# Cross-attention of a small transformer: v stationary on two column tiles, probabilities normalised ahead, scores one batch ahead, and expert rows returned by token

## The edit

The probabilities are divided by their sums before they are transposed: VectorE adds up the exponentials and takes the reciprocals, GpSimd multiplies. The 16 heads are cut into 4 groups of 4, each with 3 chunks of 26 keys: 12 chunks of 104 rows per tile. The block-diagonal values (104 x 64) are the stationary operand, and the transposed probabilities of both tiles (256 columns) stream past them, with the two halves of a product's heads on two column tiles. The result comes out transposed, so the turn ahead of Wo and VectorE's division behind the product are gone, and projection and residual are done once per batch. Scores, maxima and exponentials are done one batch ahead, places one round later, and the rounds are written out instead of looped. The opening computes the values before the keys. Each dispatched row carries its token's number in a 257th column; GpSimd scatters the expert rows by token as each expert ends, rows of unused places go nowhere, and layer 1 reads its rows with one plain transfer per batch.

```diff
+TCP = 78
+HB = 4
+KC = 3
...
@@ gpsimd
+            def normalise(r, t):
+                u = 2 * r.parity + t
+                gp.wait_ge(dn.sem, dn.at(r, 2 * t + 2))
+                gp.tensor_tensor(prob[:, u, :, 0:TC], prob[:, u, :, 0:TC], rden[:, u][:, :, None].broadcast_to([P, H, TC]), ALU.mult).then_inc(nz.sem, 1)
...
             def body(r):
-                if r.shift(1).valid:
-                    keys(r.shift(1))
-                    values(r.shift(1))
+                if r.shift(2).valid:
+                    keys(r.shift(2))
                 if r.shift(-1).valid:
                     scales_of(r.shift(-1), ln2, rs2, ap2, mv2, vare2, rstd2, nmean2, nmr2)
+                if r.shift(1).valid:
+                    values(r.shift(1))
+                    normalise(r.shift(1), 0)
                 if r.shift(-2).valid:
                     scatter(r.shift(-2))
...
+                if r.shift(3).valid:
+                    scales1(r.shift(3))
+                if r.shift(1).valid:
+                    normalise(r.shift(1), 1)
+            for n in range(B + 2):
+                body(Round(0, n, B))
...
+            def give_back(r):
+                if r.shift(2).valid:
+                    keep_ids(r.shift(2))
+                gp.wait_ge(idk, r.n + 1)
+                gp.wait_ge(ye.sem, ye.at(r))
+                for t in range(CAP // P):
+                    gp.indirect_dma_start(out=ytok, out_offset=bass.IndirectOffsetOnAxis(ap=eids[:, bass.ds(r.n * 2 + t, 1)], axis=0),
+                                          in_=yex[:, r.parity, t, :], in_offset=None, bounds_check=B * TQ - 1,
+                                          oob_is_err=False).then_inc(stored[r.parity], 16)
...
-            gather(0, 5)
-            gathers = (5, 7, 9, 11, 13, 15, NT)
-            for n in range(len(gathers) - 1):
-                body3(Round(0, n, B), gathers[n:n + 2])
-            for n in range(len(gathers) - 1, B + 3):
+            for n in range(B + 3):
                 body3(Round(0, n, B))
@@ sync
+            for u in range(2):
+                sp.wait_ge(stored[u], 2 * 16 * (E // 2))
+            yv = ytok.rearrange("(b t p) d -> b p t d", t=2, p=P)
+            for n in range(B):
+                sp.dma_start(yg[:, 2 * n:2 * n + 2, :], yv[n]).then_inc(gath[n], 16)
@@ tensor
+            def attend(r):
+
                 pe.wait_ge(vb.sem, vb.at(r))
...
+                for m in range(DK):
+                    for c in range(KC):
+                        for h in (2 * m, 2 * m + 1):
+                            rows = slice(h % 2 * HB * DH, (h % 2 + 1) * HB * DH)
+                            n = h * KC + c
+                            ins = mm(ps[rows, 6, m * TQ:(m + 1) * TQ], vblk[0:KR, r.parity, n].rearrange("p h d -> p (h d)"), probT[0:KR, n], c, KC)
+                ins.then_inc(pAV.sem, 1)
...
             def body(r):
+                b, n, n2, p = r, r.shift(1), r.shift(2), r.shift(-1)
+                if n.valid:
+                    scores(n, 0)
                 if b.valid:
+                    turn(b, 0, 0)
+                    turn(b, 0, 1)
                 if p.valid:
+                    project(p)
                 if b.valid:
+                    turn(b, 0, 2)
+                if n2.valid:
+                    turn_in(n2)
+                if n.valid:
+                    scores(n, 1)
+                if b.valid:
+                    turn(b, 1, 0)
+                    turn(b, 1, 1)
+                if r.shift(-2).valid:
+                    positions(r.shift(-2))
...
+                if n2.valid:
+                    proj(n2)
                 if b.valid:
+                    turn(b, 1, 2)
                 if p.valid:
                     turn_router(p)
                 if b.valid:
+                    attend(b)
+                if p.valid:
+                    router(p)
...
@@ vector
+            def sums(r, t):
+                u = 2 * r.parity + t
+                dv.wait_ge(ex.sem, ex.at(r, t + 1))
+                dv.tensor_reduce(den[:, t], prob[:, u, :, 0:TC], AX_X, ALU.add).then_inc(dn.sem, 1)
...
+                dv.reciprocal(rden[:, u], den[:, t]).then_inc(dn.sem, 1)
...
             def body(r):
+                p, n, pp = r.shift(-1), r.shift(1), r.shift(-2)
+                if n.valid:
+                    less_max(n, 0)
+                if pp.valid:
+                    choose(pp)
+                if p.valid:
+                    residual1(p)
+                    norm2(p)
+                if n.valid:
+                    sums(n, 0)
+                    less_max(n, 1)
                 if pp.valid:
                     place(pp, True)
...
                     place(pp, False)
...
+                if r.shift(3).valid:
+                    norm1(r.shift(3))
                 if n.valid:
+                    sums(n, 1)
```

More of the change, by code:

```diff
@@ L25 @@
 SLOTS = E * CAP
+ROW = D + 1
+NOBODY = 2 * B * TQ
 I = 704
@@ L43 @@
 ORDER = (0, 1, 2, 3, 8, 9, 4, 5, 6, 7, 12, 13, 10, 11, 14, 15)
[L44 to L49, removed]
+TCP = 78
+HB = 4
+KC = 3
+KB = TCP // KC
+NH = H // HB
+NC = NH * KC
+KR = HB * KB
+NG = 3
 class Round:
@@ L351, in build, with in_bank @@
         NQ = B * TQ // NB
+        def in_bank(r):
+            return 4 if r.n < 2 else 5
         block = ctx.enter_context(nc.Block())
@@ L391, in _ @@
                 sp.dma_start(b2[:, e], a["b2"][e].partition_broadcast(P)).then_inc(ldb2[e], 16)
+            for e in range(B * TQ // (P * 4)):
+                sp.dma_start(ytok.rearrange("(e p t) d -> e p t d", p=P, t=4)[e], zeros[:, :, 0:D]).then_inc(yzeroed, 16)
             sp.wait_ge(wtail, 1)
@@ L509, in scatter, with scales1 @@
                                           oob_is_err=False).then_inc(scat[r.parity][t], 16)
-            scales_of(Round(0, 0, B), ln1, rs1, ap1, mv, vare, rstd, nmean, nmr)
+            def scales1(r):
+                scales_of(r, ln1, rs1, ap1, mv, vare, rstd, nmean, nmr)
+            for n in range(2):
+                scales1(Round(0, n, B))
+            gp.wait_ge(vpad, 16)
+            gp.memset(zerosid, NOBODY).then_inc(idset, 1)
             gp.wait_ge(ek0.sem, 4)
             keys(Round(0, 0, B))
-            scales_of(Round(0, 1, B), ln1, rs1, ap1, mv, vare, rstd, nmean, nmr)
+            scales1(Round(0, 2, B))
+            keys(Round(0, 1, B))
+            normalise(Round(0, 0, B), 0)
             gp.wait_ge(vld, 16)
[L516 to L519, removed]
             values(Round(0, 0, B))
-            gp.wait_ge(zeroed, 16 * (SLOTS * D // (P * 1024)))
+            normalise(Round(0, 0, B), 1)
             def body(r):
-                if r.shift(1).valid:
-                    keys(r.shift(1))
-                    values(r.shift(1))
+                if r.shift(2).valid:
+                    keys(r.shift(2))
                 if r.shift(-1).valid:
                     scales_of(r.shift(-1), ln2, rs2, ap2, mv2, vare2, rstd2, nmean2, nmr2)
+                if r.shift(1).valid:
+                    values(r.shift(1))
+                    normalise(r.shift(1), 0)
                 if r.shift(-2).valid:
                     scatter(r.shift(-2))
[L532 to L536, removed]
+                if r.shift(3).valid:
[4 more added lines that the diff above has]
+                body(Round(0, n, B))
             gp.wait_ge(tan.sem, 2)
@@ L544, in _, with body3 @@
             gp.dma_start(wnd, a["wd"].rearrange("(h p) i -> p h i", p=P)).then_inc(ld["wnat2"], 16)
[L546 to L555, removed]
+            gp.wait_ge(yzeroed, 16 * (B * TQ // (P * 4)))
+            for n in range(E):
+                give_back(Round(0, n, E))
+            def body3(r):
                 if r.valid:
@@ L636, in _, with k0, v0 @@
         def _(pe):
-            ring = (ps[:, 4], ps[:, 5])
             def mm(o, l, r, k, n):
                 return pe.matmul(o, l, r, start=(k == 0), stop=(k == n - 1))
-            def k0():
-                pe.wait_ge(ld["ctxT"], 16)
[L644 to L652, removed]
+            def k0(c):
+                pe.wait_ge(ld["w0k"], 16)
+                for n in range(2):
+                    cols = slice(n * B * TC // 2, (n + 1) * B * TC // 2)
+                    for k in range(DK):
+                        ins = mm(ps[:, 2 * c + n, 0:B * TC // 2], w0[:, 1, k, c * P:(c + 1) * P], ctxT[:, k, cols], k, DK)
+                    ins.then_inc(pk0.sem, 1)
+            def v0():
+                pe.wait_ge(ld["ctxT"], 16)
                 pe.wait_ge(ld["w0v"], 16)
@@ L767, in turn_out, with turn @@
-            def turn_out(r, t):
-                pe.wait_ge(nv.sem, nv.at(r, 2 * t + 2))
-                if t == 1 and r.shift(-1).valid:
-                    pe.wait_ge(eX2.sem, eX2.at(r.shift(-1)))
-                for k in range(DK):
-                    ins = pe.transpose(ps[:, 7, k * P:(k + 1) * P], ao[:, t, k * P:(k + 1) * P], ident[:])
-                ins.then_inc(pOT.sem, 1)
-            def project(r, t):
-                pe.wait_ge(eOT.sem, eOT.at(r, t + 1))
```

(156 more changed lines are left out.)

279 lines of the change are left out of this document (97 added, 182 removed).

## The program it belongs to

```python
# layer 0, attention (per batch: 256 tokens, 77 keys, 16 heads of 16)
scores = jnp.einsum('bqhd,bkhd->bhqk', Q, K) / scale
attn = jax.nn.softmax(scores, axis=-1)
out = jnp.einsum('bhqk,bkhd->bqhd', attn, V).reshape(B, T_q, D)
return out @ Wo.T
# layer 0, experts (S = 2048 tokens, E = 8, C = 256 places per expert)
idx = jnp.argmax(gates, axis=-1)
mask1 = one_hot(idx) * (locations1 < C)
dispatched = jnp.einsum('sec,sm->ecm', dispatch_mask, x)
h = jax.nn.gelu(jnp.einsum('ecm,emf->ecf', dispatched, w1) + b1[:, None, :])
expert_out = jnp.einsum('ecf,efm->ecm', h, w2) + b2[:, None, :]
out = jnp.einsum('sec,ecm->sm', combine_weights, expert_out)
```

## The kernel as it stood

| what | value |
|---|---|
| median of three runs | 495.56 us |
| lowest and highest | 495.47 and 495.81 us |
| the profiled execution's own time | 493.4 us |
| its span in the profile | 491.2 us |
| busy in the span: TensorE, VectorE, ScalarE, GpSimd | 86%, 51%, 41%, 37% |
| round of the attention, from one query projection to the next (90.44 to 108.48 us) | 18.04 us |

### Its profile

The page is one execution under the profiler, slowest core; times in us unless marked ns, Lnnn a source line. Parts: engine busy times, 40 slices in busy tenths (PEclk is TensorE's granted clock), DMA queues, the critical chain, the costliest instruction groups (busy, mean ns, idle before and its releaser), DMA issues.

```text
span 491.2 us, 7055 instructions
## 1 busy us (share of the span) xinstructions
PE 423.8 (86%) x2256; PEld 331.4 (67%) x2256; DVE 252.1 (51%) x577; ACT 203.0 (41%) x381; POOL 180.8 (37%) x284
## 2 busy tenths in 40 slices
PE   5779899999999758999999999989896999398284
PEld 3567787888889734888888888657663788233142
DVE  1244485586576433562001100347659587449876
ACT  2224565556555421511222220443522335687462
POOL 4232454454351222100000000488876575265144
PEclk9979999999999885999999999979999999689788
DMA  7399500000000002465566430221000000000013
GB/s 257 108 336 372 178 3 21 23 0 21 21 1 23 22 18 76 162 214 168 216 225 208 133 119 21 70 69 42 14 1 0 0 2 0 1 1 1 1 64 107
DMA packets 18331, 40.79 MB, mean 83 GB/s; under 512 B 2261, under 2 KB 12943, under 8 KB 16127
## 3 DMA queue, kind: packets, MB, share of 16 engines
q1 hardware_dynamic: 14239, 32.89, 19.6%
q0 software_dynamic: 1888, 5.46, 3.6%
q10 hardware_dynamic: 2176, 2.10, 1.2%
HBM read 31.57 MB, written 9.04 MB: 83 GB/s over the span
## 4 chain that ended last, share of the span: by engine, by line
PE 45%; issue 17%; DVE 14%; POOL 14%; DMA 4%; ACT 4%; SPq 1%; DVEq 0%; POOLq 0%; ACTq 0%
PE ps L640 38%; POOL rstd L482 3%; POOL wbuf L566 3%; POOL pool L552 2%; PE ps L716 2%; DMA dispatched<-pool 2%; PE ps L680 1%; DVE hmaxs L1700 1%; POOL wbuf L593 1%; PE ps L742 1%; DVE mx L1373 1%; DVE pool L1687 1%; DVE st L1356 1%; POOL nmean L477 1%; DMA ctxT<-in_ctxT 1%
## 5 line engine op out<-in xcount | busy, mean ns | idle before, releaser
L640 PE MATMUL ps<-dspT,wbuf 128*128 128x256 f32 x256 | 56.6, 379 | 0.0
L640 PE MATMUL ps<-wbuf,pool 128*128 128x256 f32 x256 | 56.4, 379 | 0.0
L1214 ACT ACTIVATE pool<-ps,b 128x256 f32<-128x256 f32 x64 | 26.8, 471 | 70.5 <-PE ps L640 70.4
L552 POOL DMA_INDIRECT pool<-expert_rows,slotg x16 | 16.2, 1009 | 103.1 <-DMA expert_rows<-pool 99.4
L640 PEld LDWEIGHTS ps<-wbuf,pool 128*128 128x128 f32 x256 | 48.6, 190 | 6.6
L640 PEld LDWEIGHTS ps<-dspT,wbuf 128*128 128x128 f32 x256 | 48.1, 190 | 6.6 <-issue 0.3
L1146 ACT ACTIVATE xn<-x,nmr,rstd 128x256 f32<-128x256 f32 (+1 forms) x64 | 35.0, 595 | 36.3 <-POOL nmr L484 36.2
L1548 DVE TENSOR_TENSOR pool<-ps,b 128x512 f32<-128x512 f32 x8 | 5.5, 692 | 83.9 <-PE ps L640 83.9
L477 POOL TENSOR_TENSOR nmean<-zeroc,mv 128x2 f32<-128x2 f32 x32 | 7.3, 229 | 92.1 <-DVE mv L1360 91.8
L640 PE MATMUL ps<-pool 128*128 128x136 f32 x320 | 40.9, 279 | 0.0
L640 PEld LDWEIGHTS ps<-pool 128*128 128x128 f32 x320 | 38.8, 191 | 0.0
(11 more groups left out here) (214 smaller groups left out, 836.6 us busy)
## 6 DMA issues: line engine op xcount, KB each, us to landing
wbuf<-in_w SPq DMA_DIRECT2D x16, 1024.0 KB, 5.4
dispatched<-pool SPq DMA_DIRECT2D x4, 512.0 KB, 7.3
dsp<-dispatched SPq DMA_DIRECT2D x8, 256.0 KB, 5.5
expert_rows<-pool ACTq DMA_DIRECT2D x8, 256.0 KB, 6.4
out<-x SPq DMA_DIRECT2D x8, 256.0 KB, 2.1
x<-in_x SPq DMA_DIRECT2D x1, 1536.0 KB, 9.8
w0b<-in_w SPq DMA_DIRECT2D x4, 256.0 KB, 5.3
b<-in_b SPq DMA_DIRECT2D x8, 128.0 KB, 6.2
```

The costliest lines, as they stand in the source:

```text
L552: gp.indirect_dma_start(out=yg[:, t, :], out_offset=None, in_=yexp, in_offset=bass.IndirectOffsetOnAxis(ap=slotg[:, t:t + 1], axis=0)).the ...
L640: return pe.matmul(o, l, r, start=(k == 0), stop=(k == n - 1))
L1214: act.activation(hid[:, r.parity, f], ps[:, 2 + f // 2, (f % 2) * CAP:(f % 2 + 1) * CAP], ACT.Gelu_apprx_tanh, bias=b1[:, bass.ds(r.n * FK ...
```

## A guess before measuring

Attention rounds were taken to be limited by several engines in turn, layer 1 by waits on ScalarE. From 495.6 us, 8 for the attention and 6 for layer 1 were taken off: about 481 us, range 471 to 491.

## Timing with the edit

Faster: a run takes 1.1% less time than it did.

The changed kernel takes 489.36 us (median of four runs) against 495.51 us before (the three executions above and the profiled one): 6.15 us less, ratio 0.9885 (95% interval 0.9853 to 0.9918). The two profiled executions differ by less, 491.2 to 487.5 us of span, 3.7 us; the profiled run of before, at 493.4 us, lies 2.2 us under its median. The profiles are used here to say where the time went, the medians for how much it is. Beside the experiments the kernel before was timed again and had medians of 494.91 and 495.52 us, so differences between kernels of less than about 1 us are not read.

A forecast was written before the change was run, and what follows sets the result against it.

The forecast's parts named there:

- 8 us from the attention: Attention: eight rounds give 12 us, the opening gives back some of about 4 us; net about 8 us less.
- 6 us from layer 1: Layer 1: without 16 gathers of about 1.0 us each on GpSimd, batches paced by waits on ScalarE; 6 us less.
- The product of the values: Attention: 24 instructions of 256 columns take about 3.2 us per round instead of 4.96 if column tiles overlap.
- The serial price: Product of the values: eight instructions of 256 columns take 1.99 us, so 24 without overlap would take 6.0.
- strongest way to slower: Attention: no column-tile overlap, GpSimd and VectorE hold each other up; round 19.5 us, kernel near 505; slower by over 0.2%: 0.11.
- The work per round: Attention, per round: TensorE about 14.8 us of work, VectorE about 14, GpSimd about 13.
- The round: Attention: a round near 16.5 us instead of 18.04, limited by several engines in turn, with waits between them.
- the sum, which counted eight equal rounds: Attention: eight rounds give 12 us, with no separate term for the last rounds or the clock.
- The opening: Before the first transposes: sum, reciprocal and GpSimd's product, about 4 us, give back some of the rounds' gain.

## Afterwards

### Why the prediction was right in direction and wrong in size

Forecast were 8 us from the attention and 6 us from layer 1, 481 us in all; measured were 489.36, 6.15 us less than before.

**Main cause of the measured outcome.** Two parts carry it. Returning the expert rows by token as each expert ends takes 16 gathers off GpSimd in layer 1: with the return by place put back alone the kernel took 492.02 us, 2.66 more. The attention and the rest bring about 3.5 us: TensorE's work per round fell from 16.82 to 14.96 us, mainly because the product of the values takes 2.81 us instead of 4.96, but the round fell only from 18.04 to 17.28. The gain is less than half of the forecast for three reasons: the rounds did not follow TensorE's work, TensorE's clock fell in the last two of them, and in layer 1 TensorE itself left less to win than was taken off.

- **The product of the values: right in size, partly by luck.** Forecast were about 3.2 us per round instead of 4.96, by overlap of two column tiles, with 6.0 us if they did not overlap. It takes 2.81. But with the two tiles used one after the other it took 3.29, not 6.0. The serial price, taken from instructions with a stationary operand 128 wide (0.249 us per 256 columns), does not hold for one 64 wide (0.137 us). So the strongest way to slower, which began with the price of 6.0, could not come about.
- **The work per round: right.** Forecast for TensorE were 14.8 us, measured 14.96; for VectorE about 14, measured 13.5 to 14.8; for GpSimd about 13, measured 12.1.
- **The round: this is the step that failed.** "I expect a round near 16.5, limited by several engines in turn" put 1.7 us of waits on TensorE's 14.8; they were 2.3 on 14.96, and the round 17.28. Two loops through the engines' queues held it. On VectorE a small step reads the positions of an earlier batch, after which TensorE may write the router's PSUM bank again; it stands behind 2.9 us of work for another batch. On GpSimd the scatter stands ahead of the scales of a norm, and ScalarE copies the attended rows for the projection only after that norm. Moving the small VectorE step ahead of that work, alone, left three rounds at 17.4 us on average, as they were. Cutting VectorE's sums of the exponentials to a twentieth left the same three at 17.8. Moving the VectorE step and ScalarE's norm both, with the same work, gave 16.7 on average and 16.59 in the last two. So 16.5 was nearly within reach of this work, but not in this order. Six rounds at the forecast gain of 1.55 us would be 9.3; they brought 5.2.
- **The last rounds and the clock: left out of the sum, which counted eight equal rounds.** In the last two rounds TensorE has no later batch to prepare, waits 4.44 us, and the granted clock behind the wait was 0.54 of full, near the lower of its two levels (1.2 of 2.4 GHz); the values took 5.00 and 4.50 us instead of 2.81. With products whose result nobody reads put into those waits the clock stayed at 1.00 and the kernel took 486.48 us, 2.88 us less; the stage itself was 3.1 us shorter. The kernel before also had a low clock there (0.85 from 162.5 to 173.6 us), with smaller waits; four groups of TensorE took 1.7 us more in it than in a full round. So only a part of the 2.9 us is a loss against the kernel before.
- **The opening: right in size.** Sum, reciprocal and GpSimd's product were to cost about 4 us ahead of the first transposes. They stand there from 33.95 to 38.04 us, 4.1 us, and TensorE fills 2.8 of them with the next batch's scores. The first round beginning 4.6 us later is another thing, one more tile of scores ahead of it. What the opening costs the whole kernel, no run shows by itself.
- **Layer 1: the gathers' cost was real, the limit behind them was wrong.** Taken off were 6 us, because GpSimd was busy 37.2 of 45.9 us and the batches would then be paced by waits on ScalarE. Putting the old return back cost 2.66 (3.1 us of layer 1 in the profile). TensorE was busier than GpSimd in that stretch already, 41.98 of 45.90 us, so its waits left at most 3.9 us to win. Without the gathers it works through the batches without a gap, 30.75 of 30.75 us, 4.28 us a batch. Before the change too, once the gathers were through, the last batches came 4.28 us apart (GpSimd's products at 355.85 and 360.13 us), so only what the gathers added to that pace could be won.

### What to carry to other kernels

When the engine that paces a loop gets less work, ask next which small step it waits for, and where in the other engines' queues that step stands. Here a 0.17 us step stood behind 2.9 us of unrelated work, and there was a second such loop, so that mending one left the steady rounds as they were. Take the busiest engine of a stage as the bound of what another engine's relief can bring: 41.98 of 45.90 us on TensorE stood in the same row as GpSimd's 37.2. Price an instruction from a row with the same width of stationary operand, not only the same number of columns. Look at the last turns of a pipelined loop by themselves: there the engine runs out of work to fill its waits, and here a falling clock took back 2.9 us.

### What the runs showed of the hardware that was not expected

- A float32 instruction of 256 columns took 0.249 us with a 128 x 128 stationary operand, 0.137 us with a 104 x 64 one whose neighbours use the same column tile, and 0.117 us (2.81 / 24) with products that alternate between the two tiles. In groups of 16, operands 128 and 77 wide cost the same, 3.68 and 3.66 us. For two tiles of 64 the alternation thus gained 3.29 / 2.81 = 1.17 times, against an order that still changed the tile three times. The Trainium skill, page "TensorE: Matmul & The Clock Gate", section "Measured speedup vs the span model", gives 2.38 times for three column tiles of 32; no run here has that case, and the measured 1.17 is what counts for two tiles of 64.
- TensorE's clock after a wait was not the same each time: behind 4.44 us of idling the stretch had 0.54 of full, behind 2.48 us once 1.00 (the small VectorE step moved alone), and behind 2.46 us 0.66 (ScalarE's norm moved too). With products in the wait it was 1.00 both times.
